# A shared LoRA pair multiplied into the layer's weight, and the other LoRA factors' high and low parts stacked in one tile

**Profile.** One profiled execution on the slowest core, in us unless ns is written; L12 is line 12 of the kernel. 1 busy time (PEld: TensorE's weight loads), 2 busy tenths in 40 slices (PEclk: granted clock), 3 DMA queues, 4 the chain that ended last, 5 costly groups with the idle time before them and its releaser, 6 DMA issues. The chain is left out here.

```text
span 456.2 us, 6746 instructions
## 1 busy us (share of the span) xinstructions
PE 447.9 (98%) x2006; PEld 362.6 (79%) x2006; DVE 406.4 (89%) x623; ACT 308.0 (68%) x539; POOL 342.0 (75%) x277
## 2 busy tenths in 40 slices
PE   7999999999999999999999999999999999999997
PEld 5877878878888888886788888888888777787875
DVE  3799999989999899999999899999999979787641
ACT  5567687666666776775676666797887889696310
POOL 3539999869999987998998889998998998231100
PEclk8899999999999999999999999999999999999999
DMA  8574643441000002000000140001000001111112
GB/s 300 193 238 138 223 142 102 176 181 50 1 1 0 1 2 92 2 0 2 0 0 2 34 164 0 1 1 61 33 1 2 0 1 43 50 48 46 46 63 77
DMA packets 11316, 28.73 MB, mean 63 GB/s; under 512 B 1264, under 2 KB 1648, under 8 KB 10000
## 3 DMA queue, kind: packets, MB, share of 16 engines
q1 hardware_dynamic: 11136, 28.04, 17.5%
q10 hardware_dynamic: 144, 0.26, 0.2%
HBM read 24.10 MB, written 4.19 MB: 62 GB/s over the span
## 5 line engine op out<-in xcount | busy, mean ns | idle before, releaser
L468 PE MATMUL psum<-mixed,wgu 128*128 128x512 f32 x896 | 247.5, 394 | 0.3 <-DVE wd L1048 0.2
L978 DVE SCALAR_TENSOR_TENSOR acc<-psum,kc,acc 128x512 f32<-128x512 f32 x336 | 233.8, 742 | 2.1 <-ACT acc L649 1.2
L468 PEld LDWEIGHTS psum<-mixed,wgu 128*128 128x128 f32 x896 | 166.4, 188 | 40.0 <-DVE resid L989 2.3
L887 POOL TENSOR_TENSOR resid<-resid,part 128x512 f32<-128x512 f32 x112 | 145.7, 1300 | 2.3 <-ACT part L661 1.9
L480 PE MATMUL psum<-hid,wd 128*128 128x512 f32 x448 | 137.1, 391 | 0.0
L649 ACT ACTIVATE acc<-psum,kc 128x512 f32<-128x512 f32 x112 | 76.4, 683 | 60.4 <-PE psum L468 45.0
L869 POOL TENSOR_TENSOR acc<-acc 128x512 f32<-128x512 f32 x56 | 74.7, 1334 | 40.2 <-ACT acc L641 38.6
L480 PEld LDWEIGHTS psum<-hid,wd 128*128 128x128 f32 x448 | 83.9, 188 | 19.0 <-DVE acc L978 1.0
L989 DVE SCALAR_TENSOR_TENSOR resid<-psum,kc,resid 128x512 f32<-128x512 f32 x112 | 82.7, 741 | 0.0
L661 ACT ACTIVATE part<-psum,kc 128x512 f32<-128x512 f32 x112 | 75.9, 679 | 0.1
L875 POOL TENSOR_TENSOR hid<-acc,hid 128x512 fp32r<-128x512 f32 x56 | 73.1, 1306 | 1.5 <-ACT hid L654 1.5
(11 more groups left out here) (114 smaller groups left out, 378.5 us busy)
## 6 DMA issues: line engine op xcount, KB each, us to landing
load<-codes SPq DMA_DIRECT2D x22, 256.0 KB, 3.3
resid<-codes SPq DMA_DIRECT2D x20, 256.0 KB, 3.1
load<-x_rows SPq DMA_DIRECT2D x4, 1024.0 KB, 6.1
resid<-x_phase SPq DMA_DIRECT2D x4, 1024.0 KB, 6.0
out<-acc SPq DMA_DIRECT2D x16, 256.0 KB, 2.0
load<-lora_a SPq DMA_DIRECT2D x1, 1024.0 KB, 4.8
load<-lora_b SPq DMA_DIRECT2D x1, 1024.0 KB, 5.1
kx<-k_raw SPq DMA_DIRECT2D x3, 256.0 KB, 5.8
```

Source lines behind the costliest of these rows:

```text
L468: last = pe.matmul(t, wgu_v[:, it, kind, g, :], mixed_v[:, tb % 2, half, g, :], start=(half == 0), stop=(half == 1))
L887: pool.tensor_tensor(r, r, part[:, n % 3, :].rearrange("p (b o) -> p b o", b=BB), ALU.add).then_inc(added, 1)
L978: dve.scalar_tensor_tensor(a, bank(name, u, g), sgu[:, u % IT, kind, g:g + 1], a, ALU.mult, ALU.add).then_inc(freed["dve"], 1)
```

**Old kernel.**

- median of 3 runs: 457.12 us (457.07 to 458.45)
- profiled execution, own time: 458.0 us
- span in the profile: 456.2 us
- PE busy (matmul): 447.9 us, 98%
- VectorE (DVE) busy: 406.4 us, 89%
- ScalarE (ACT) busy: 308.0 us, 68%
- GpSimd (POOL) busy: 342.0 us, 75%

**Reference program.**

```python
# block 1
x = x + ffn(mix(x, cond_128))          # ffn: down(silu(gate(x)) * up(x)), dequantized weights
# block 2, on y = grouped_conv(x) + ctx + bias
base_out = jnp.matmul(y, kernel) + bias
A_eff = jnp.einsum('bn,nri->bri', gate, lora_A)      # gate is one-hot, rank 32
B_eff = jnp.einsum('bn,nor->bor', gate, lora_B)
Ax = jnp.einsum('bri,bti->btr', A_eff, y_flat)
delta_flat = jnp.einsum('bor,btr->bto', B_eff, Ax)
Ax_s = jnp.einsum('ri,bti->btr', lora_A_shared, y_flat)
delta_flat = delta_flat + jnp.einsum('or,btr->bto', lora_B_shared, Ax_s)
out = x + base_out + delta
```

**Change tried.** The shared LoRA pair leaves the token blocks' tiles. Instead its product, A_shared times B_shared, is made once by 4 matmuls (`fold`, the high and low parts stacked on 96 rows), one in each of steps 22 to 25, and VectorE adds each to the float32 kernel (`add_fold`) ahead of the kernel's split. The 64 rows left of the per-sample factors are stacked as high part over low part on 128 rows: the down projection takes 8 matmuls instead of 12, a linear tile's LoRA part 2 instead of 3. For that the result's high part is written twice, and VectorE adds the two halves of the sum by way of a scratch tile. The loads of the shared factors and of the kernel are issued in front of the third residual load, the convolution weights' load after them. Not shown: the lines that declare semaphores, the new entry in the list of engines, and the branch that calls `fold`.

```diff
@@ -38,10 +38,10 @@
 LORA_A_AT, LORA_B_AT = UNITS - 11, (UNITS - 6, UNITS - 4, UNITS - 3, UNITS - 2)
-SHARED_A_AT = UNITS - 8
+SHARED_AT = IT + 1
+FOLD_AT = IT + MIX_AT + 1
 KERNEL_AT = (UNITS - 6, UNITS - 4, UNITS - 4, UNITS - 3)
 KERNEL_LO_AT = (UNITS - 6, UNITS - 4, UNITS - 3, UNITS - 2)
-SHARED_AT = (UNITS - 2, UNITS + 2, UNITS + 6, UNITS + 10)
 FIRST_TURN = UNITS - 12
@@ -96,6 +96,8 @@
         out.append((("lora_a", v - LORA_A_AT), "dve2"))
+    if 0 <= v - FOLD_AT < PH:
+        out.append((("fold", v - FOLD_AT), "fold"))
     if v in LORA_B_AT:
@@ -235,18 +237,19 @@
         lb_f = la_f
-        shb_f = load[64:96, 1536:2048]
-        sha_f = att_rows[:, :, :].rearrange("p n k -> p (n k)").rearrange("p (k r) -> p k r", k=PH)
-        ar = wgu[:, 3072:6144].rearrange("p (k h t r) -> p h k t r", h=2, k=PH, t=TB)
+        sh_f = (load[0:96, 0:512], load[0:96, 512:1024])
+        sh_r = (convw[0:96, 0, 0:H], convw[0:96, 1, 0:H])
+        sums = kx[0:64, 0:TOK]
+        ar = wgu[:, 3072:5120].rearrange("p (k t r) -> p k t r", k=PH, t=TB)
...
         kr = wgu[:, 6144:10240].rearrange("p (k h c m) -> p h k c m", h=2, k=PH, c=C)
-        br = wd[0:96, 0:4096].rearrange("p (t h c m) -> p h t c m", h=2, t=TB, c=C)
+        br = wd[:, 0:2048].rearrange("p (t c m) -> p t c m", t=TB, c=C)
         turned = (load[:, 4096:4608], load[:, 4608:5120])
@@ -270,7 +273,7 @@
         def axr(tb):
-            return hid[0:96, (UNITS - LAG - 1 + tb % 2) % HBUF, :, :]
+            return hid[:, (UNITS - LAG - 1 + tb % 2) % HBUF, :, :]
         staged = acc_f[:, 0:3 * TOK].rearrange("p (s t) -> p s t", s=3)
@@ -389,19 +393,21 @@
                     is_freed(sp, "zero", IT - 1, 1)
-                    sp.dma_start(conv_f, conv).then_inc(conv_in, 16)
+                    for n in range(2):
+                        sp.dma_start(sh_f[n], shared[:, H * n:H * (n + 1)]).then_inc(shared_in, 16)
+                    for k in range(PH):
+                        sp.dma_start(k_f(k), k_raw[:, 512 * k:512 * (k + 1)]).then_inc(k_rest_in[k], 16)
                 sp.dma_start(resid[:, tb * BB:(tb + 1) * BB, :, :],
...
                 load_rows(tb)
+                if tb == 2:
+                    sp.wait_ge(sh_lo, 2)
+                    sp.dma_start(conv_f, conv).then_inc(conv_in, 16)
...
             sp.wait_ge(agg_ready, TB)
-            sp.dma_start(sha_f.rearrange("p k r -> p (k r)"), shared[:, H:]).then_inc(shared_in, 16)
-            for k in range(PH):
-                sp.dma_start(k_f(k), k_raw[:, 512 * k:512 * (k + 1)]).then_inc(k_rest_in[k], 16)
-            sp.dma_start(shb_f, shared[64:96, 0:H]).then_inc(shared_b_in, 16)
             is_filled(sp, "lora_a", PH - 1)
@@ -519,6 +525,13 @@
+            def fold(k):
+                t = claim("fold", k)
+                if k == 0:
+                    pe.wait_ge(sh_lo, 2)
+                pe.matmul(t, sh_r[0][:, k * P:(k + 1) * P], sh_r[1], start=True, stop=True).then_inc(filled, 1)
             def gate_b(quarter):
@@ -535,13 +548,12 @@
                     is_freed(pe, "lora_a", PH - 1)
-                    pe.wait_ge(sh_lo, 1)
-                n = 0
                 for k in range(PH):
-                    for w, x in THREE:
-                        last = pe.matmul(t[0:96, :], ar[:, w, k, tb, :], lin_in[:, tb % 2, x, k, :, :].rearrange("p b o -> p (b o)"),
-                                         start=(n == 0), stop=(n == 11))
-                        n += 1
+                    for x in ((0, 1), (0, 1), (0, 1), (1, 0))[k]:
+                        rows = 64 if x else P
+                        last = pe.matmul(t[0:rows, :], ar[:, k, tb, 0:rows],
+                                         lin_in[:, tb % 2, x, k, :, :].rearrange("p b o -> p (b o)"),
+                                         start=(k == 0 and x == 0), stop=(k == PH - 1 and x == 0))
                 last.then_inc(filled, 1)
@@ -555,12 +567,12 @@
                 if c == 0:
+                    is_freed(pe, "lora_b", tb // 2 * 2 + 1)
+                    pe.wait_ge(ax_hi, 3 * tb + 3)
+                pe.matmul(t, br[:, tb, c, :], axr(tb)[:, 0, :], start=False, stop=False)
+                if c == 0:
                     is_freed(pe, "ax", tb)
-                    is_freed(pe, "lora_b", tb // 2 * 2 + 1)
-                    pe.wait_ge(sh_b_lo, tb + 1)
-                for n, (w, x) in enumerate(THREE):
-                    last = pe.matmul(t, br[:, w, tb, c, :], axr(tb)[:, x, :], start=False, stop=(n == 2))
-                last.then_inc(filled, 1)
+                pe.matmul(t, br[0:64, tb, c, :], axr(tb)[0:64, 1, :], start=False, stop=True).then_inc(filled, 1)
@@ -715,7 +729,7 @@
                 is_filled(act, "lora_a", k)
-                act.activation(ar[:, 0, k, :, 0:64],
+                act.activation(ar[:, k, :, 0:64],
                                bank("lora_a", k)[:, 0:GB * R].rearrange("p (t r) -> p t r", t=TB),
@@ -723,20 +737,21 @@
                 for h in range(2):
-                    last = act.activation(br[0:64, 0, 2 * half + h, 2 * cols:2 * cols + 2, :].rearrange("p c m -> p (c m)"),
+                    last = act.activation(br[0:64, 2 * half + h, 2 * cols:2 * cols + 2, :].rearrange("p c m -> p (c m)"),
                                           bank("lora_b", quarter)[64 * h:64 * h + 64, 0:H // 2], ACT.Copy)
...
                 t = bank("ax", tb)
-                act.wait_ge(ax_pads, 2 * min(tb + 1, 2))
+                act.wait_ge(ax_pads, min(tb + 1, 2))
+                act.activation(axr(tb)[64:96, 0, 0:256], t[0:32, 0:256], ACT.Copy).then_inc(ax_hi, 1)
+                act.activation(axr(tb)[96:128, 0, 256:512], t[32:64, 256:512], ACT.Copy).then_inc(ax_hi, 1)
                 act.activation(axr(tb)[0:32, 0, 0:256], t[0:32, 0:256], ACT.Copy)
-                act.activation(axr(tb)[32:64, 0, 256:512], t[32:64, 256:512], ACT.Copy)
-                act.activation(axr(tb)[64:96, 0, :], t[64:96, :], ACT.Copy).then_inc(ax_hi, 1)
+                act.activation(axr(tb)[32:64, 0, 256:512], t[32:64, 256:512], ACT.Copy).then_inc(ax_hi, 1)
             def kernel_hi(k):
-                act.wait_ge(k_rest_in[k], 16)
+                is_freed(act, "fold", k)
                 is_filled(act, "up", UNITS - 8 + k, G - 1)
@@ -764,17 +779,10 @@
                     turned_hi(q)
-                if v == SHARED_A_AT:
-                    act.wait_ge(shared_in, 16)
-                    is_filled(act, "up", UNITS - 9, G - 1)
-                    act.activation(ar[:, 0, :, :, 64:96], sha_f.unsqueeze(2).to_broadcast([P, PH, TB, R]),
-                                   ACT.Copy).then_inc(sh_hi, 1)
-                if v in SHARED_AT:
-                    if v == SHARED_AT[0]:
-                        act.wait_ge(shared_b_in, 16)
-                        is_filled(act, "down", UNITS - 7, C - 1)
-                    act.activation(br[64:96, 0, SHARED_AT.index(v), :, :].rearrange("p c m -> p (c m)"), shb_f, ACT.Copy)\
-                       .then_inc(sh_b_hi, 1)
+                if v == SHARED_AT:
+                    act.wait_ge(shared_in, 32)
+                    for n in range(2):
+                        act.activation(sh_r[n], sh_f[n], ACT.Copy).then_inc(sh_hi, 1)
@@ -804,6 +812,7 @@
                     act.wait_ge(conv_in, 16)
+                    is_filled(act, "fold", PH - 1)
                     r = slice(256 * (u - CONVW_AT), 256 * (u - CONVW_AT + 1))
@@ -900,15 +909,16 @@
                 is_filled(pool, "down", UNITS - LAG - 1 + tb, C - 1)
-                pool.memset(axr(tb)[0:32, :, 256:512].bitcast(F32), 0.0).then_inc(ax_pads, 1)
-                pool.wait_ge(ax_pads, 2 * tb + 1)
-                pool.memset(axr(tb)[32:64, :, 0:256].bitcast(F32), 0.0).then_inc(ax_pads, 1)
-                pool.wait_ge(ax_pads, 2 * tb + 2)
-            def shared_a_lo():
-                pool.wait_ge(sh_hi, 1)
-                pool.tensor_tensor(ar[:, 1, :, :, 64:96], sha_f.unsqueeze(2).to_broadcast([P, PH, TB, R]),
-                                   ar[:, 0, :, :, 64:96], ALU.subtract).then_inc(sh_lo, 1)
+                pool.memset(axr(tb).bitcast(F32), 0.0).then_inc(ax_pads, 1)
+                pool.wait_ge(ax_pads, tb + 1)
+            def shared_lo(n):
+                r = slice(32 * n + 32, 32 * n + 64)
+                pool.wait_ge(added, (SHARED_AT - LAG + 1) * POOLED)
+                pool.wait_ge(sh_hi, n + 1)
+                pool.tensor_tensor(sh_r[n][r, :], sh_f[n][r, :], sh_r[n][r, :], ALU.subtract).then_inc(sh_lo, 1)
+                pool.wait_ge(sh_lo, n + 1)
@@ -937,8 +947,9 @@
                     mixing_step(*step)
-                if u == SHARED_A_AT:
-                    shared_a_lo()
+                if u == SHARED_AT:
+                    for n in range(2):
+                        shared_lo(n)
                 for k in range(PH):
@@ -1036,33 +1047,38 @@
                 dve.wait_ge(la_hi, k + 1)
-                dve.tensor_tensor(ar[:, 1, k, :, 0:64],
+                dve.tensor_tensor(ar[:, k, :, 64:128],
```

(51 more changed lines are left out.)

**After the run.** About level: a run takes 0.50% more time than it did.

| | before | changed |
|---|---|---|
| median of 12 runs each | 457.22 us | 459.73 us |
| ratio, 95% interval | | 1.0050 (1.0038 to 1.0062) |
| span in the profile | 456.2 us | 457.6 us |
| PE matmuls in the trace | 2,006 | 1,978 |

A forecast was written before the change was run, and what follows sets the result against it. The prediction took TensorE to bound the kernel where the change acts. A 6.35 us saving in the tail less 1.8 us of costs in the mixing stage gave 4.5 us less, 452.6 us, range 450.6 to 455.4 us.

The forecast's parts named there:

- a saving of 6.35 us in the tail: After the feed-forward steps: 28 of 32 dropped matmuls count at 0.227 us each, 6.35 us less, two waits cancelling.
- a cost of 1.8 us in the feed-forward stage: Mixing stage: 0.9 us of PE, 0.6 us of VectorE additions that do not fit, 0.3 us for GpSimd's subtractions.
- the five matmuls dropped in the first projection and the first tile: At 369 to 379 us, where PE waits for ScalarE and VectorE: only one of the five counts as saved.
- 0.48 us ahead of one: Ahead of the last projection: PE's wait for VectorE's chain grows from about 0.25 to 0.48 us.
- The split of the shared factors: Near step 15: GpSimd's two subtractions of about 1.3 us meet little idle time, 0.3 us more, an estimate.
- The fold: Mixing stage: 4 matmuls cost PE 0.9 us; VectorE's 4 additions mostly fit, 0.6 us for those that do not.
- The rival named: VectorE and GpSimd cannot absorb the new work, VectorE's transpose chain binds every tile: 6 us back, 458.8 us; slower 0.05.

**Why the prediction was wrong.**

The forecast was 452.6 us, 4.5 us faster; measured were 459.73 us against 457.22 us, 2.5 us slower. It was made of a saving of 6.35 us in the tail and a cost of 1.8 us in the feed-forward stage. By one trace each, the stretch from the last SiLU (the activation of the last feed-forward step) to the end took 2.4 us less, and the feed-forward stage ahead of it 4.3 us more.

**The main cause: a matmul on 64 rows between matmuls on 128 rows adds more time (0.39 us) than one matmul fewer saves (0.227 us).** Each of the 16 linear tiles has two LoRA matmuls after the change, the second of them on 64 rows, where it had three on 96 rows before. The prediction counted matmuls and gave each 0.227 us. That held for the count (32 fewer in the linear layer, 4 more for the fold) and for the stream of matmuls on 96 or 128 rows, and it failed for the 16 on 64 rows: this is the step that went wrong. The weight load of such a matmul was not hidden under the matmul ahead of it, nor was the next load hidden under it: the trace shows 0.35 and 0.24 us of idle time in the weight loads, the matmul took 0.43 us instead of 0.23, and three convolution matmuls behind it 0.88 us instead of 0.69. From the start of one tile's kernel matmuls to that of the next tile's it was 4.56 us before and 4.71 us after, with one matmul fewer. With that matmul on all 128 rows, 64 of them zeros, it was 4.31 us and the kernel took 455.06 us, 4.7 us less than the changed one and faster than before. In the kernel before, cutting one matmul of each tile from 96 to 64 rows, and nothing else, made it 463.07 us, 5.9 us slower. The Trainium skill ("TensorEngine Tiling (Array Packing)", section "Key Properties") states that a change of tiling mode drains the TensorE, and its section "Available Configurations" lists 64 rows by 128 columns, and 128 rows by 64 columns too, as modes of their own. The traces agree for rows, though they show only the idle weight loads and not what holds them; they do not agree for columns, since the down projection of LoRA mixes weights of 128 and 64 columns, and with the 64-row matmul put on 128 rows its 8 matmuls take 1.84 us, 0.23 us each.

**The rest of the tail came near the forecast, in part by luck.** With the 64-row matmul put on 128 rows, the stretch from the last SiLU to the end is 81.07 us against 88.10 before, 7.0 us less where 6.35 were forecast. Two terms were off in opposite ways. Of the five matmuls dropped in the first projection and the first tile the prediction counted one, 0.23 us; up to the second tile's kernel matmuls the stretch was 1.1 us shorter (12.78 against 13.87 us), since VectorE's subtraction of the shared rows, 0.70 us, had ended the chain there before. And PE waits 1.0 us for VectorE ahead of two later down projections, where the prediction had 0.48 us ahead of one.

**The split of the shared factors cost 2.0 us, not 0.3.** The prediction saw that GpSimd has two subtractions of 1.3 us more near feed-forward step 15 and little idle time there, and put the cost at 0.3 us. The time from that step's SiLU to the next one's went from 5.44 to 7.61 us: 2.66 us of work stood in order ahead of the product of gate and up, ScalarE waited 2.7 us for it with the eviction of the down tile behind, and PE waited for that bank. Of that, 0.5 us came back in the next two steps, and 0.3 us were lost again in the third. With the subtractions on 8 columns of 512 it was 5.44 us again and the kernel took 457.71 us, 2.0 us less.

**The fold was sized right in its own steps, and cost more later.** Forecast were 1.5 us; the four steps of the fold grew by 1.36 us, of which 0.2 us came back in the next. But 0.79 us more came later, from step 28 to 29, which the change touches only by a wait. VectorE's first split of the convolution weights took 0.41 us in the kernel before and 1.23 us now, when it came 0.34 us after the start of an operation of GpSimd instead of together with it. With the fold's matmuls and additions on 8 columns of 512 it took 0.41 us again, and the step 5.44 instead of 6.26 us. That GpSimd's operation is the reason rests on these traces; no run moved it alone. The prediction did not see that a delay on VectorE moves it against GpSimd.

**The rival named was half right.** The prediction's way to a slower time, 458.8 us (its own numbers, 452.6 and 6 back, give 458.6), was that VectorE and GpSimd cannot absorb their new work in the feed-forward stage, and that VectorE's transpose chain binds every shorter tile. The first came true: 4.3 us more in that stage. The second did not: with the 64-row matmul put on 128 rows the tail's tiles ran at PE's pace, 4.31 us for 19 matmuls, 0.227 us each, apart from the two waits named above. The 64-row matmul is in neither.

With both the 64-row matmul put on 128 rows and the split shortened to 8 columns (which leaves out most of the shared factors' low parts), the kernel took 453.17 us, 6.6 us less than the changed one, where the two alone gave 4.7 and 2.0 us. The prediction's terms with these two put in, 6.35 us less, 1.5 for the fold, 2.0 for the split and 4.7 for the 64 rows, make 1.9 us slower, 459.1 us. That is 0.6 us under the measured 459.73 us and no test of its own, as two of the terms come from the runs, and the 0.79 us after the fold and the larger saving in the tail stand against each other in it. What stays open: these 0.6 us, 0.3 us of the longer feed-forward stage, after step 29, and why the fold on 8 columns still costs 0.67 us; no run took these apart.

**What to carry to other kernels.**

A matmul's price is not only its moving columns. When a change cuts contraction rows to 64 in a stream of full matmuls, look at the weight loads' idle time in the trace, and try it on all rows with zeros beside them: here that alone was worth 4.7 us. Work put ahead of the step's chain on an engine that has little idle time in that step can be paid nearly in full (2.0 of 2.66 us), however much idle time it has on average (25% here). It may do better at the end of the step's chain, or in a step where that engine waits; no run here tried that.

**What the runs showed of the hardware.**

- Matmuls on 96 and 128 rows mix freely at 0.227 us for 512 columns; one on 64 rows between them costs 0.20 us on itself and 0.19 us on those behind it. Rows of other counts, and several matmuls on 64 rows in a row, were not run.
- Weights of 128 and 64 columns mix at no cost: 8 matmuls in 1.84 us.
- A subtraction of GpSimd on 32 rows by 512 columns takes 1.29 us, as long as one on 128 rows; on 8 columns it takes 0.20 us.
- One VectorE subtraction of 128 by 256 from SBUF took 0.41 us where it started together with an operation of GpSimd, and 1.23 us where GpSimd's had started 0.34 us earlier.
